# Token-by-token rows for two gathered mixtures, and zero products on TensorE around a seam

**Profiler page.** One profiled execution on the slowest core, in us unless ns is written; L12 is line 12 of the kernel. 1 busy time (PEld: TensorE's weight loads), 2 busy tenths in 40 slices (PEclk: granted clock), 3 DMA queues, 4 the chain that ended last, 5 costly groups with the idle time before them and its releaser, 6 DMA issues. The chain is left out here.

```text
span 749.2 us, 12095 instructions
## 1 busy us (share of the span) xinstructions
PE 670.7 (90%) x3726; PEld 525.8 (70%) x3726; DVE 562.8 (75%) x1141; ACT 433.4 (58%) x986; POOL 382.7 (51%) x335
## 2 busy tenths in 40 slices
PE   8599877889999978999999999999979899899955
PEld 3144332477777766899998998888868767778854
DVE  6999999757333587898988888888877989534445
ACT  3897765333443236777776776676743278555540
POOL 0599879265675535353453223332404167777740
PEclk9799999989999999999999999999998999999987
DMA  5746511395233402012111015000029322333337
GB/s 151 297 156 233 216 50 49 127 338 184 90 108 86 134 1 78 29 64 65 42 64 37 21 50 210 1 1 1 22 95 366 119 84 92 107 100 105 101 104 247
DMA packets 41728, 82.91 MB, mean 111 GB/s; under 512 B 5817, under 2 KB 25026, under 8 KB 40642
## 3 DMA queue, kind: packets, MB, share of 16 engines
q1 hardware_dynamic: 34784, 63.64, 24.3%
q0 software_dynamic: 6720, 18.36, 8.2%
q10 hardware_dynamic: 162, 0.14, 0.1%
HBM read 59.24 MB, written 22.87 MB: 110 GB/s over the span
## 5 line engine op out<-in xcount | busy, mean ns | idle before, releaser
L2846 ACT ACTIVATE a_p_exp<-psum,a_nmax 128x256 f32<-128x256 f32 x128 | 59.6, 471 | 55.8 <-DVE a_nmax L3015 55.8
L2945 POOL TENSOR_TENSOR a_rr<-a_ss,eps 128x8 f32<-128x8 f32 x32 | 6.5, 204 | 157.3 <-DVE a_ss L2996 157.3
L645 POOL TENSOR_TENSOR m_dbu<-m_du,m_b_all 128x1024 f32<-128x1024 f32 x31 | 73.6, 2389 | 9.5 <-DVE m_du L731 6.9
L739 DVE TENSOR_TENSOR_SCAN m_hst<-psum,m_dbu 128x1024 f32<-128x1024 f32 x32 | 73.1, 2284 | 0.0
L2709 PE MATMUL psum<-a_kT,a_qT 128*128 128x256 f32 x256 | 61.8, 385 | 1.4 <-ACT a_kT L2838 1.4
L391 PE MATMUL psum<-m_hc,ident 128*128 128x512 f32 x128 | 61.9, 606 | 0.0
L2279 POOL DMA_INDIRECT x_rows<-norm_rows,f_rows_i x47 | 46.4, 987 | 28.8 <-DVE f_rows_i L2437 14.8
L2284 POOL DMA_INDIRECT expert_rows<-y_rows,f_puts_i x47 | 48.2, 1026 | 20.0 <-issue 10.7
L495 ACT ACTIVATE psum<-m_delta,m_an 128x510 f32<-128x510 f32 x64 | 41.4, 679 | 23.0 <-DVE m_hst L739 21.9
L2947 POOL TENSOR_TENSOR a_rr<-a_rr,mhalf 128x8 f32<-128x8 f32 x32 | 52.4, 1637 | 2.5
L2709 PEld LDWEIGHTS psum<-a_kT,a_qT 128*128 128x128 f32 x256 | 46.9, 193 | 6.9 <-ACT a_qT L2835 1.6
(11 more groups left out here) (362 smaller groups left out, 2193.5 us busy)
## 6 DMA issues: line engine op xcount, KB each, us to landing
expert<-in_experts SPq DMA_DIRECT2D x16, 608.0 KB, 8.7
m_b_all<-b_rows SPq DMA_DIRECT2D x8, 1024.0 KB, 6.0
norm_rows<-xn SPq DMA_DIRECT2D x12, 512.0 KB, 5.1
experts<-in_experts SPq DMA_DIRECT2D x8, 608.0 KB, 6.8
k_raw<-m_side SPq DMA_DIRECT2D x16, 256.0 KB, 2.0
a_keys<-k_raw SPq DMA_DIRECT2D x16, 256.0 KB, 2.7
added<-expert_rows SPq DMA_DIRECT2D x16, 256.0 KB, 5.9
w_raw<-in_moe SPq DMA_DIRECT2D x9, 384.0 KB, 4.2
```

Of the source, the lines that this page charges most:

```text
L645: pool.tensor_tensor(dbu[:, k % DBU_RING, :, :], du[:, h, :, :], b_all[:, n:n + 1, :].to_broadcast([P, G, HALF]), ALU.mult).then_inc(dbu_r ...
L739: dve.tensor_tensor_scan(hst[:, k % HST_RING, :], da_banks(k), dbu[:, k % DBU_RING, :, :].rearrange("p g t -> p (g t)"), 0.0, ALU.mult, AL ...
L2846: ins = act.activation(pe_[:, n % 2, m, :], bank(hh)[:, tile * L:(tile + 1) * L], ACT.Exp, bias=nmax[:, n % 2, m:m + 1], accum_out=rsum[:, ...
```

**Old kernel.**

| what | value |
| --- | --- |
| time, median of 3 runs | 750.49 us (749.4 to 756.92) |
| profiled execution, its own time / its span | 751.01 us / 749.2 us |
| mean granted clock of TensorE | 0.961 |
| busy: TensorE / VectorE / ScalarE / GpSimd | 90% / 75% / 58% / 51% |
| chain that ended last: GpSimd / TensorE / DMA | 6% / 5% / 3% |
| `added<-expert_rows`, 16 loads of 256 KB, issue to landing | 5.9 us median |
| `norm_rows<-xn`, 12 stores of 512 KB, issue to landing | 5.1 us median |

**Reference program.**

```python
sg = scores.reshape(T, G, E // G)
gidx = jax.lax.top_k(sg.max(axis=-1), TOPK_G)[1]
...
topi = jax.lax.top_k(masked, TOPK)[1]
weights = jnp.take_along_axis(scores, topi, axis=1) * ROUTE_SCALE
combine = jnp.zeros((T, E), xt.dtype).at[jnp.arange(T)[:, None], topi].add(weights)
h = jax.nn.silu(jnp.einsum('td,eid->eti', xt, W1)) * jnp.einsum('td,eid->eti', xt, W3)
expert_out = jnp.einsum('eti,edi->etd', h, W2)
y = jnp.einsum('etd,te->td', expert_out, combine)
z = jax.nn.silu(xt @ Ws1.T) * (xt @ Ws3.T) @ Ws2.T
return (y + z).reshape(B, S, D)
```

**Change tried.** The pick of a token becomes the fast index: the copies lie at row token * picks + k, in both mixtures, and the marks from which the row numbers are made follow. The stores of the normed rows write 1 KB pieces at a distance of 4 KB (2 KB in the first mixture). The results of all picks of a token then lie side by side, and one load for two tiles of 128 tokens brings all picks: 4 loads of 1 MB instead of 16 of 256 KB in the second mixture, 4 of 512 KB instead of 8 of 256 KB in the first. And `keep_warm`, products of zeros whose results nobody reads, is called at two places: in the last step of attention, ahead of each wait for the probabilities (4 products each), and around the tables of the second mixture (3 products after each table).

```diff
-ADDED = [(f"added{k}", [P, NT, DM], F32) for k in range(4)] + [("diag", [P, 2, NT, P], F32)]
+ADDED = [("added", [P, NT, 4 * DM], F32)] + [("diag", [P, 2, NT, P], F32)]
...
-        row = np.arange(self.picks)[None, :, None] * T + np.arange(NT)[None, None, :] * P + np.arange(P)[:, None, None]
+        row = np.arange(NT)[None, None, :] * P + np.arange(P)[:, None, None]
+        row = row * self.picks + np.arange(self.picks)[None, :, None]
...
         for k in range(self.picks):
-            sp.dma_start(self.x_rows[k * T + h * HALF:k * T + (h + 1) * HALF, :].rearrange("(t p) f -> p t f", p=P),
-                         self.sh.xn[:, :, :]).then_inc(self.rows_out[h], 16)
+            rows = self.x_rows.rearrange("(t p k) f -> k p t f", p=P, k=self.picks)[k, :, h * TPH:(h + 1) * TPH, :]
+            sp.dma_start(rows, self.sh.xn[:, :, :]).then_inc(self.rows_out[h], 16)
...
                 for q in range(NT // 2):
-                    for k in range(picks):
-                        at = k * T + 2 * q * P
-                        sp.dma_start(added[k][:, 2 * q:2 * q + 2, :],
-                                     sparse.y_rows[at:at + 2 * P, :].rearrange("(t p) f -> p t f", p=P)).then_inc(added_in[q], 16)
+                    at = picks * 2 * q * P
+                    sp.dma_start(added[:, 2 * q:2 * q + 2, :],
+                                 sparse.y_rows[at:at + picks * 2 * P, :].rearrange("(t p k) f -> p t (k f)", p=P, k=picks))\
+                        .then_inc(added_in[q], 16)
...
                 pe.wait_ge(mix.silu_s, 5)
-                for k in range(picks):
+                table(0)
+                pe.wait_ge(mix.hid_s, 5)
+                for k in range(1, picks):
+                    keep_warm(pe, sh, 5, 3)
                     table(k)
+                keep_warm(pe, sh, 5, 3)
                 down(J0 + 4)
...
                 for q in range(NT // 2):
-                    pe.wait_ge(added_in[q], 16 * picks)
+                    pe.wait_ge(added_in[q], 16)
                     for t in (2 * q, 2 * q + 1):
                         for k in range(2):
-                            mm = pe.matmul(bank(q)[:, (t % 2) * DM:(t % 2 + 1) * DM], diag[:, k, t, :], added[2 + k][:, t, :],
+                            mm = pe.matmul(bank(q)[:, (t % 2) * DM:(t % 2 + 1) * DM], diag[:, k, t, :], added[:, t, (2 + k) * DM:(3 + k) * DM],
...
                     for hh in range(HP):
+                        if t == NUA - 1:
+                            keep_warm(pe, sh, 2, 4)
                         pe.wait_ge(pn_s, HP * t + hh + 1)
```

More of the change, by code:

```diff
@@ L1191, in first_sparse_block @@
         experts_w = overlaid(nc, [("unused0", [P, room], F32), ("experts0", [P, experts * EXP_W], F32)])["experts0"]
-        added = overlaid(nc, [("unused1", [P, room], F32)] + [(f"u_added{k}", [P, NT, DM], F32) for k in range(picks)])
-        added = [added[f"u_added{k}"] for k in range(picks)]
+        added = overlaid(nc, [("unused1", [P, room], F32), ("u_added", [P, NT, picks * DM], F32)])["u_added"]
         before = pick_slot[0:1, :, :, :].rearrange("p k t e -> p (k t e)")[:, 0:EXTRA_B * experts].rearrange("p (x e) -> p x e", e=experts)
@@ L1758, in picks_added @@
                 def picks_added(q):
-                    dve.wait_ge(added_in[q], 16 * picks)
+                    dve.wait_ge(added_in[q], 16)
                     for k in range(picks):
@@ L1764, in picks_added @@
                         for t in (2 * q, 2 * q + 1):
-                            dve.scalar_tensor_tensor(x[:, t, :], added[k][:, t, :], weights_of[:, k, t:t + 1], x[:, t, :],
+                            dve.scalar_tensor_tensor(x[:, t, :], added[:, t, k * DM:(k + 1) * DM], weights_of[:, k, t:t + 1], x[:, t, :],
                                                      ALU.mult, ALU.add).then_inc(final, 1)
@@ L1885, in sparse_block @@
         experts_hi, experts_lo = sh.experts_hi, sh.experts_lo
-        added = [sh.added[f"added{k}"] for k in range(picks)]
+        added = sh.added["added"]
         const_in, mask_ready, rank_ps, table_part, table_ps, rows_ready, places_ready, shared_back, weighed, slots_kept, lg_kept = (
```

**Estimate beforehand.** The surest gain was in the second mixture's closing chain of sixteen load issues, with queues full at 361 GB/s. Savings of 3 + 1 + 0.5, given as 4.5 to 5 us, led to 745.7 us, range 741.5 to 749.5 us.

**Effect.** Change in run time: -0.43%.

The changed kernel takes 745.62 us (median of 22 executions, 740.65 to 749.39), against 749.55 us (744.29 to 756.92) for the kernel before on the same chip: a ratio of 0.9957, with a 95% interval of 0.9939 to 0.9976, which is 1.8 to 4.6 us less. The ratio is taken over the fast executions of both kernels and is not the quotient of the two medians (0.9948). The profiled execution took 745.23 us and has a span of 743.4 us.

What follows compares the result with a forecast made beforehand.

Steps and rivals of the forecast that it cites:

- The sum of 4.5 to 5 us: Whole kernel: 3 us from the second mixture's loads, 1 us from attention's end, 0.5 us from the first mixture's loads.
- The loads: End of second mixture: four loads of 4 KB pieces at about 400 GB/s, last landing 3.6 us sooner, counted as 3 us.
- The forecast's caution: End of second mixture: TensorE at half clock may become the limit, so 3 us counted instead of 3.6 us.
- Zero products at the end of attention: Last attention step: eight zero products fit into waits on VectorE and keep TensorE's clock up, saving about 1 us.
- Half clock at the first gate and up product: Around 565 us: no zero product right ahead, so nothing counted; up to 2.5 us more if lifted too.
- Zero products around the tables: Second mixture's tables: VectorE is the chain, 3.40 us of lane marks, so faster products free little; counted 0.
- The first mixture: First mixture's loads: their number halves, counted as 0.5 us saved.
- The way to a slower kernel: Stores at 4 KB distance and gathers land a fifth later, loads' gain lost: about 754 us; slower by over 1%: 0.04.

**Why the prediction was right in its time, and where its terms were off.**

The forecast was 745.7 us and 745.62 us was measured. That the two are so close is in part luck. The forecast took 4.8 us off 750.49 us, the median of three executions of the kernel before; the median of 22 is 749.55 us, and the gain by the ratio is 3.2 us, with 1.8 to 4.6 us open. The sum of 4.5 to 5 us lies at the upper end of that. The start was too high and the gain too large, and the two errors offset each other.

The main cause of the gain is the second mixture's whole-token loads: the queues moved 395 to 420 GB/s in 4 KB pieces where they had moved up to 361 GB/s in 1 KB pieces, and 4 loads landed 13.9 us after the first issue where 16 had taken 16.6 us.

That this part carries most of the gain is shown by crossing the parts. On one chip the kernel with the zero products of attention alone took 749.20 us, and 746.82 us with the new layout as well; with the zero products around the tables alone it took 749.04 us, and 746.14 us with the layout as well. By the means the layout gave 2.2 us there, with a 95% interval of 0.9 to 3.6 us (24 executions with it, 24 without). Over all chips the five kernels with the new layout of the second mixture and 4 loads measured 0.9957 (the whole change), 1.0007 (no zero products), 0.9976 (no zero products, and the first mixture as before), 0.9989 (zero products of attention) and 0.9972 (zero products around the tables), on average 0.9980; the three with zero products but the old layout measured 1.0002 (both places), 1.0018 (attention) and 1.0006 (tables), on average 1.0009. The difference is 0.29%, or 2.1 us; without the whole change itself it is 0.23%, or 1.7 us. The traces give the same size: from the first load's issue to the end of the kernel 19.3 to 19.9 us with the new layout, on average 19.6 us, and 21.1 to 22.0 us without, on average 21.6 us.

One of the five speaks against it: the layout without any zero products measured 1.0007, with an interval of 0.9974 to 1.0041, at a mean granted clock of 0.958 against 0.9625 of the kernel before. With the layout in the second mixture alone, again without zero products, 0.9976 was measured (0.9944 to 1.0007). That the layout does not need the zero products is likely from this and not proven. The trace of every one of the five has the shorter load stretch, 13.9 to 14.1 us, with and without zero products.

Point by point:

- The loads, counted at 3 us. The mechanism was right. The profiled pair gave 2.74 us, but the mean over kernels, up to the end, 2.05 us. The forecast took the last landing at 13 us behind the first issue; it came at 13.9 us. Two stores of the result, issued at 733.41 and 735.84 us, moved 0.5 MB through the same queues ahead of it, and in the last 2 us the rate fell to 274 GB/s; how much of the 0.9 us is due to either was not tested. The forecast's caution that TensorE at half clock may become the limit was borne out: with the layout in the second mixture alone the chain at the end ran through sixteen products in 6.50 us instead of through the last loads, and with the layout and the zero products of attention in 6.55 us; from the first issue to the end both took 19.9 us, not 19.3. This term was 3 us and is about 2.1 us.
- Which property of the loads: the pieces and the number of issues both seem to count. Eight loads in the old 1 KB pieces took 15.3 us, at 350 to 352 GB/s. Fewer issues thus gave some 1.3 us of the profiled 2.7 us, and 4 KB pieces in 4 issues the other 1.4 us. Sixteen loads in 4 KB pieces, which were to separate the two, brought a cost of their own: each filled 64 partitions only, and they moved 223 to 234 GB/s.
- Zero products at the end of attention, counted at 1 us. Locally they do that: from the last softmax to the logits the four traces with them show 9.5 us each, the seven without 9.5 to 12.0 us, on average 10.9 us. In the time of the whole kernel it was not seen: these products alone measured 1.0018 (0.9994 to 1.0042). Where the 1.2 us of the profiled pair went is not settled. On to the gather lists the traces with them still take less, 44.1 us on average against 45.1 us, but those without go from 43.2 to 46.9 us, which can hide it.
- Half clock at the first gate and up product, where nothing was counted. In the profiled pair it gave most of 1.55 us from logits to lists (35.74 to 34.19 us). Three kernels without any zero product had 33.7 to 33.8 us there, and one with those of attention 35.0 us, so this is where the half clock happened to fall in one execution, and counting nothing was right.
- Zero products around the tables, counted at 0, as VectorE was taken to be the chain there. For the lists this was right: with these products alone the half clock behind the tables disappeared, and the lists were ready no sooner (34.9 us behind the logits), as VectorE was busy 31.51 us of these. Behind the lists it was not quite nothing in the traces: the stretch from there to the first load took 130.1 us on average in the four traces with these products and 130.7 us in the seven without. The times are too coarse for 0.6 us; these products alone measured 1.0006 (0.9980 to 1.0033).
- The first mixture, counted at 0.5 us: this step failed. From the first load's issue to the first add took 3.52 us before and 3.65 us after. The first add used to wait for two loads of 256 KB and now waits for one of 512 KB, so half the issues did not bring its data sooner. From the first load's issue to attention's last softmax the five kernels with the new loads there and the six with the old ones both took 298.9 us on average.
- The way to a slower kernel, by stores at 4 KB distance and gathers from such rows, did not come about: the stores landed in 5.2 us against 5.1 us and the 47 gathers in 3.0 us against 3.2 us (medians), and with the layout without zero products the stretch of gathers and scatters took 130.7 us, as before.

So the predicted time came out with a load term that was 0.9 us too high and 0.5 us that did not exist. Of the 3.2 us measured, about 2.1 us are the loads. The other 1.1 us has the size of the zero products' local gains in the traces and is not shown by the times, as the zero products alone measured no gain (1.0002, 0.9971 to 1.0034). That the two parts give more together than apart is not ruled out by the times, nor is chance in the clock: the 22 executions of the whole change had a mean granted clock of 0.967, and the kernel before had 0.958 to 0.964 beside the other kernels; at 3.9 us for 0.01 the 0.003 to the nearest of these would be 1.1 us, an estimate.

**What to carry to other kernels.**

When several loads bring what one consumer needs together, lay the rows so that one long piece holds all of it: here that saved issues and raised the rate, from 350 GB/s in 1 KB pieces to about 415 GB/s in 4 KB pieces. Then look at what waits behind the load: here TensorE, idle for 8 us and more, was at half clock (0.50) when the first data landed, and in two traces the end came 0.6 us later for it. Zero products that keep a clock up may be worth nothing in the time of the kernel, as here (1.0002 and 1.0018 alone) in spite of a stage that was 1.2 us shorter, and one profiled pair is not enough to judge them, as the half clock falls elsewhere from execution to execution.

**What the hardware showed that was not expected.**

- The time of the same kernel goes with TensorE's mean granted clock: over 70 executions of the kernel before, 744 to 754 us, with 3.9 us for each 0.01 of it (correlation -0.77). The Trainium skill's page "TensorE: Matmul & The Clock Gate" (section "Part 1: The HAM clock gate") says that the number of slow products differs between runs of one kernel; the runs here agree.
- Loads of 64 partitions moved 223 to 234 GB/s at a DMA share above 1, against 412 to 418 GB/s for 128 partitions in the same 4 KB pieces, and the kernel was 0.8% slower (1.0079). A DMA share near 1 thus does not say that the rate is at its best.
- One core's load from DRAM ran at 412 to 420 GB/s for 4 us in the whole change, and at 412 to 418 GB/s for 6 us with the layout alone. The Trainium skill's page "DMA: Bandwidth & Descriptors" (section "Where 436 GB/s comes from") says that the DRAM side binds such transfers at about 358 GB/s for a core, and gives 425 GB/s for a transfer of 16 MB; the rate here, with the kernel on one core, is above the first figure and near the second.
